# A routed mixture-of-experts stage: tiles transposed in place in three row buffers, gathered one group ahead

## What was changed

- Three homes for routed tiles instead of two: `zin[0]`, `zin[1]`, and `marks` with `ranks`. A tile is transposed where it lies, in place, and split from there; there is no `turned` copy any more. `HOMES` says which tile lives where.
- The first two or three tiles of a group (`EARLY`: 3, 3, 2) are gathered one group ahead, the others when their home comes free, that is when the tile in it has been split (`zh_set`, `zl_set`), not when it has been transposed.
- VectorE transposes tiles 0 and 1 of the next group before the last `gate_up` of the current one, tile 2 (where early) after it, and splits these before its first result of the window. The last tile of a group of four is transposed and split ahead of half 4, the last one of the smallest group ahead of half 3.
- The second products alternate between `ps2` and `psT` (two banks each) from shared group 8 on, not in the routed stage alone.
- The token lists in DRAM are set in contiguous runs for each partition, and free slots hold one value, T, instead of T plus the partition.

```diff
--- before.py
+++ after.py
...
+    HOMES = (0, 1, 2, 0, 1, 2, 0, 2, 1, 2)
+    EARLY = (3, 3, 2)
...
-        turned = [marks[:, 0:PAIR * C], ranks[:, 0:PAIR * C]]
-        spread = marks[:, PAIR * C:PAIR * C + QUARTERS * TILES].rearrange("p (t r) -> p t r", t=QUARTERS)
+        homes = [[zin[0][:, :]], [zin[1][:, :]], [marks[:, 0:D // 2], ranks[:, 0:D // 2]]]
+        spread = marks[:, D // 2:D // 2 + QUARTERS * TILES].rearrange("p (t r) -> p t r", t=QUARTERS)
...
+        def home_of(grp, t):
+            return HOMES[grp.at + t]
+
+        def quarters_of(grp, t):
+            return -(-tile_rows(grp, t) // SQ)
+
+        def pieces(grp, t):
+
+            found, at = [], 0
+            for area in homes[home_of(grp, t)]:
+                n = min(area.shape[1] // WIDE, quarters_of(grp, t) - at)
+                if n > 0:
+                    found.append((area[:, 0:n * WIDE], at, n))
+                at += n
+            return found
+
+        def quarter_home(grp, t, q):
+
+            area, at, n = [piece for piece in pieces(grp, t) if piece[1] <= q < piece[1] + piece[2]][0]
+            return area[:, (q - at) * WIDE:(q - at + 1) * WIDE]
 
         def gathered(grp, t):
 
-            q = grp.at + t
-            each = 16 * QUARTERS
-            if q % 2 == 0:
-                return PER // 2 * each * (grp.n - 1) + (q // 2 + 1) * each
-            whole = (PER // 2 - 1) * each + 16 * (LAST % P // SQ)
-            return whole * (grp.n - 1) + min((q // 2 + 1) * each, whole)
+            every = [16 * (1 if k == PER - 1 else QUARTERS) * (HOMES[k] == home_of(grp, t)) for k in range(PER)]
+            return sum(every) * (grp.n - 1) + sum(every[:grp.at + t + 1])
+
+        def back_to_same_home(grp, t):
+
+            k = grp.at + t
+            return next(d for d in range(1, PER) if HOMES[(k - d) % PER] == HOMES[k])
+
+        def by_token(z, t, at, n):
+
+            return z[:, :, t * P + at * SQ:t * P + (at + n) * SQ].rearrange("p c (g n) -> p g c n", n=SQ)
+
+        def by_quarter(area, n):
+
+            return area.rearrange("p (g c n) -> p g c n", g=n, c=C)
+
+        def alternates(grp):
+
+            return grp.kind == "routed" or not isinstance(grp.k, int) or grp.k >= LEAD - 1
 
         def down_bank(grp, t):
 
-            return ps2 if grp.kind == "shared" or slot_at(grp, t) == 0 else psT
+            return psT if alternates(grp) and slot_at(grp, t) == 1 else ps2
...
-            return (0, 0, 3, 4)[t] if grp.kind == "shared" else t * halves // UNITS[grp.i]
+            if grp.kind == "shared":
+                return (0, 0, 3, 4)[t]
+            return (0, 0, 0, 4)[t] if EARLY[grp.i] == 3 else (0, 0, 3)[t]
 
         def window(prev, nxt):
 
             halves = [("half", t, b) for t in range(prev.nt) for b in range(2)] if prev else []
-            what, tiles = "tile", nxt.nt if nxt else 0
-            if nxt and nxt.kind == "routed":
-                what, tiles = "unit", UNITS[nxt.i]
             order = []
             for a in range(max(len(halves), 1)):
-                order += [(what, t, None) for t in range(tiles) if turn_at(nxt, t, len(halves)) == a]
+                tiles = [t for t in range(nxt.nt if nxt else 0) if turn_at(nxt, t, len(halves)) == a]
+                late = [t for t in range(nxt.nt if nxt else 0) if turn_at(nxt, t, len(halves)) == a + 1]
+                order += [("tile", t, None) for t in tiles]
                 order += halves[a:a + 1]
+                if nxt and nxt.kind == "routed":
+                    order += [("turn", t, None) for t in late if t >= EARLY[nxt.i]]
...
-                sp.dma_start(list_of[n][0:whole * P, :].rearrange("(a p) c -> p a c", p=P),
+                sp.dma_start(list_of[n][0:whole * P, :].rearrange("(p a) c -> p a c", p=P),
...
-            nc.gpsimd.iota(tokens[:, :], [[0, TILES]], base=T, channel_multiplier=1).then_inc(list_made, 1)
+            nc.gpsimd.memset(lists[0][:, :, 0], float(T)).then_inc(list_made, 1)
...
-            nc.gpsimd.iota(tokens[:, :], [[slots % P, E], [0, PER]], base=0, channel_multiplier=1).then_inc(list_made, 1)
...
-            nc.gpsimd.tensor_tensor(nobody[:, :], lists[0][:, :, 0], nobody[:, :], ALU.subtract).then_inc(merged, 1)
+            nc.gpsimd.tensor_scalar(merged_at[:, :], lists[0][:, :, 0], -float(T), 0.0, ALU.add, ALU.max).then_inc(merged, 1)
             pool.wait_ge(merged, 3)
-            nc.gpsimd.tensor_scalar(nobody[:, :], nobody[:, :], 0.0, float(T + P - 1), ALU.max, ALU.min).then_inc(merged, 1)
+            nc.gpsimd.tensor_scalar(merged_at[:, :], merged_at[:, :], float(T + P - 1), None, ALU.min).then_inc(merged, 1)
             pool.wait_ge(merged, 4)
-            nc.gpsimd.tensor_copy(tokens[:, :], nobody[:, :]).then_inc(merged, 1)
+            nc.gpsimd.tensor_copy(tokens[:, :], merged_at[:, :]).then_inc(merged, 1)
...
-                s = slot_at(grp, t)
-                if isinstance(r, int) and r < 2:
-                    pool.wait_ge(zh_set, H + (r - 1))
-                    pool.wait_ge(zl_set, H + (r - 1))
+                s = home_of(grp, t)
+                if isinstance(r, int) and r < 3:
+                    if r < 2:
+                        pool.wait_ge(zh_set, H + (r - 1))
+                        pool.wait_ge(zl_set, H + (r - 1))
                 else:
-                    pool.wait_ge(z_turned, r - 1)
+                    d = back_to_same_home(grp, t)
+                    pool.wait_ge(zh_set, (grp.tile + t) - (d - 1))
+                    pool.wait_ge(zl_set, (grp.tile + t) - (d - 1))
                 pool.sem_inc(passed, 1)
                 nc.gpsimd.tensor_copy(get_i[s][:, :], quads[:, :, bass.ds(r, 1)].rearrange("p a b -> p (a b)")).then_inc(got, 1)
                 pool.wait_ge(got, r + 1)
                 pool.sem_inc(passed, 1)
-                for q in range(-(-tile_rows(grp, t) // SQ)):
-                    nc.gpsimd.indirect_dma_start(zin[s][:, q * WIDE:(q + 1) * WIDE], None, z_quads,
+                for q in range(quarters_of(grp, t)):
+                    nc.gpsimd.indirect_dma_start(quarter_home(grp, t, q), None, z_quads,
...
-                for t in range(2, ahead.nt if ahead else 0):
+                for t in range(EARLY[ahead.i] if ahead else 0, ahead.nt if ahead else 0):
                     gather(ahead, t)
                 for t in range(back.nt if back else 0):
                     scatter(back, t)
-                for t in range(2 if beyond else 0):
+                for t in range(EARLY[beyond.i] if beyond else 0):
...
+            def split_turned(grp, t):
+
+                act.wait_ge(z_turned, PER * (grp.n - 1) + (grp.at + t + 1))
+                for area, at, n in pieces(grp, t):
+                    last = nc.scalar.activation(by_token(zh, t, at, n), by_quarter(area, n), ACT.Copy)
+                last.then_inc(zh_set, 1)
...
+            def turn(grp, t):
+
+                dve.wait_ge(z_got[home_of(grp, t)], gathered(grp, t))
+                for area, at, n in pieces(grp, t):
+                    last = nc.vector.transpose(area, area)
+                last.then_inc(z_turned, 1)
+
+            def split_turned(grp, t):
+
+                dve.wait_ge(zh_set, grp.tile + (t + 1))
+                for area, at, n in pieces(grp, t):
+                    last = nc.vector.tensor_tensor(by_token(zl, t, at, n), by_quarter(area, n),
+                                                   by_token(zh, t, at, n).bitcast(F32), ALU.subtract)
+                last.then_inc(zl_set, 1)
...
-                        turn_unit(nxt, 0)
-                        turn_unit(nxt, 1)
+                        turn(nxt, 0)
+                        turn(nxt, 1)
                     gate_up(cur, j)
                     low(cur, j)
                     if turning and 1 <= j <= 2:
@@ -1994,13 +1995,16 @@
                         dve.wait_ge(gate, 1)
                 if cur.kind == "routed" and isinstance(cur.n, int) and cur.n == 1 and cur.i == 1:
                     weights_listed()
+                if quartered and EARLY[nxt.i] == 3:
+                    turn(nxt, 2)
                 for what, t, half in window(prev, nxt):
-                    if what == "tile":
-                        split(nxt, t)
-                    elif what == "unit":
-                        low_of_unit(nxt, t)
-                        if t + 2 < UNITS[nxt.i]:
-                            turn_unit(nxt, t + 2)
+                    if what == "turn":
+                        turn(nxt, t)
+                    elif what == "tile":
+                        if nxt.kind == "shared":
+                            split(nxt, t)
+                        else:
+                            split_turned(nxt, t)
...
-                apart = grp.kind == "routed" and not (isinstance(grp.n, int) and grp.n == 1 and grp.at + t < 2)
+                apart = grp.kind == "routed" or (alternates(grp) and t > 0)
...
-                if cur.kind == "shared":
-                    pe.wait_ge(zh_set, cur.tile + cur.nt)
```

(77 more changed lines are left out.)

## The program it belongs to

```python
x = x + tanh(g_xattn) * conv_stage(ctx, ctx, layernorm(x))
# second stage, on flat_x = layernorm(x) with T = 8192 tokens, E_r = 7, capacity = T // 7 = 1170
shared_sum = ffn(flat_x, shared_w1, shared_w2)              # ffn(x) = (x1 * silu(x2)) @ w2, [x1, x2] = x @ w1
aff = sigmoid(flat_x @ gate_w + expert_bias)
mask = top 2 experts of each token
sel_idx = top `capacity` tokens of each expert by where(mask, aff, -1)
inp = flat_x[sel_idx]                                       # gather of 1170 rows for each expert
out = ffn(inp, routed_w1[e], routed_w2[e])
routed_sum = zeros.at[sel_idx].add(out * w)                 # scatter-add
x = x + tanh(g_ffn) * (shared_sum + routed_sum)
```

## Where the time went without the edit

| | |
|---|---|
| time, median of 3 (lowest to highest) | 4161.5 us (4155.12 to 4163.09) |
| the profiled execution, its own time | 4157.57 us |
| its span in the profile | 4155.8 us |
| TensorE busy, share of the span | 4055.6 us (98%) |
| VectorE, ScalarE, GpSimd busy | 2590.4 (62%), 1964.5 (47%), 1451.8 (35%) us |
| mean granted TensorE clock | 0.991 |

### Profiler output for the unedited kernel

How to read it: one execution, slowest core, us unless ns; L and a number is a source line. 1 busy time by engine, 2 the same in 40 slices (tenths; PEclk the granted TensorE clock), 3 DMA queues, 4 the chain that set the end, 5 groups by cost and what they waited for, 6 DMA issues and landing times.

```text
span 4155.8 us, 71591 instructions
## 1 busy us (share of the span) xinstructions
PE 4055.6 (98%) x25370; PEld 3685.7 (89%) x25370; DVE 2590.4 (62%) x3116; ACT 1964.5 (47%) x2643; POOL 1451.8 (35%) x1471
## 2 busy tenths in 40 slices
PE   8999999999999999998899999999999999999998
PEld 7999999999999999997788788878897888888987
DVE  8999999999999999996444432222334434433442
ACT  7888888888888888874111111111112212221220
POOL 2444444444444444441000034541223423433341
PEclk9999999999999999999999999999999999999999
DMA  7888988888898888889232325233534534544433
GB/s 194 218 222 216 222 217 224 216 224 219 216 222 217 222 217 223 217 222 137 82 112 71 117 67 140 78 106 84 142 95 99 116 77 102 107 91 107 94 87 48
DMA packets 283515, 632.29 MB, mean 152 GB/s; under 512 B 49275, under 2 KB 115291, under 8 KB 283385
## 3 DMA queue, kind: packets, MB, share of 16 engines
q1 hardware_dynamic: 222504, 414.05, 33.6%
q0 software_dynamic: 60880, 216.44, 28.9%
HBM read 311.44 MB, written 170.16 MB: 116 GB/s over the span
## 4 chain that ended last, share of the span: by engine, by line
PE 44%; DMA 2%; issue 2%; DVE 2%; SPq 1%; POOL 1%; ACT 1%; DVEq 0%; POOLq 0%; ACTq 0%
PE mem_acc L2027 11%; PE mem_acc L2029 11%; PE mem_acc L2028 11%; PE moe_ps L2046 3%; PE moe_ps L2047 3%; PE moe_ps L2048 3%; PE moe_psT L2047 1%; PE moe_psT L2048 1%; PE moe_psT L2046 1%; SPq L1452 1%; POOL moe_zin L1584 1%; DMA out<-moe_y,moe_add_i 1%; DMA moe_y<-out 1%; DMA out<-moe_y 1%; DVE moe_zl L1910 0%
## 5 line engine op out<-in xcount | busy, mean ns | idle before, releaser
L2027 PE MATMUL mem_acc<-moe_zh,moe_w1h 128*128 128x512 f32 (+2 forms) x2336 | 854.7, 366 | 38.0 <-DVE moe_zl L1932 19.7
L2028 PE MATMUL mem_acc<-moe_zl,moe_w1h 128*128 128x512 f32 (+2 forms) x2336 | 850.2, 364 | 0.0
L2029 PE MATMUL mem_acc<-moe_zh,moe_w1l 128*128 128x512 f32 (+2 forms) x2336 | 849.4, 364 | 0.0
L909 PE MATMUL mem_acc<-att_kv_hi,att_tz_hi 128*128 128x288 f32 x2560 | 767.3, 300 | 19.9 <-DVE att_pick L848 18.0
L911 PE MATMUL mem_acc<-att_kv_hi,att_tz_lo 128*128 128x288 f32 x2560 | 755.9, 295 | 0.0
L910 PE MATMUL mem_acc<-att_kv_lo,att_tz_hi 128*128 128x288 f32 x2560 | 755.6, 295 | 0.0
L1939 DVE TENSOR_TENSOR moe_hid<-mem_acc,moe_act_s 128x512 f32<-128x512 f32 (+2 forms) x148 | 91.7, 619 | 836.3 <-PE mem_acc L2029 728.2
L2027 PEld LDWEIGHTS mem_acc<-moe_zh,moe_w1h 128*128 128x128 f32 x2336 | 445.6, 191 | 99.8 <-issue 42.7
L909 PEld LDWEIGHTS mem_acc<-att_kv_hi,att_tz_hi 128*128 128x128 f32 x2560 | 481.7, 188 | 32.1 <-DVE att_pick L848 18.0
L2029 PEld LDWEIGHTS mem_acc<-moe_zh,moe_w1l 128*128 128x128 f32 x2336 | 445.3, 191 | 58.1
L2028 PEld LDWEIGHTS mem_acc<-moe_zl,moe_w1h 128*128 128x128 f32 x2336 | 445.8, 191 | 56.7 <-issue 0.2
(11 more groups left out here) (235 smaller groups left out, 8678.8 us busy)
## 6 DMA issues: line engine op xcount, KB each, us to landing
att_kv_lo<-att_kv POOLq DMA_DIRECT2D x126, 1152.0 KB, 9.7
att_kT<-in_cT SPq DMA_DIRECT2D x64, 512.0 KB, 6.4
att_xn<-in_x SPq DMA_DIRECT2D x64, 512.0 KB, 8.1
out<-att_x SPq DMA_DIRECT2D x64, 512.0 KB, 7.1
z_d<-att_z SPq DMA_DIRECT2D x64, 512.0 KB, 6.0
zT_d<-att_zT SPq DMA_DIRECT2D x64, 512.0 KB, 8.5
moe_y<-out SPq DMA_DIRECT2D x128, 256.0 KB
out<-moe_y SPq DMA_DIRECT2D x128, 256.0 KB
```

The lines of the kernel that those rows point to most:

```text
L909: nc.tensor.matmul(acc, w_hi[:, cols], x_hi, start=start, stop=False, skip_group_check=True)
L2027: nc.tensor.matmul(acc, w1h[j][:, c, b, :], zh[:, c, 0:w], start=(c == 0), stop=False)
L2028: nc.tensor.matmul(acc, w1h[j][:, c, b, :], zl[:, c, 0:w], start=False, stop=False)
L2029: last = nc.tensor.matmul(acc, w1l[j][:, c, b, :], zh[:, c, 0:w], start=False, stop=(c == C - 1))
```

## Measured

Change in run time: -1.6%.

| | before | changed |
|---|---|---|
| median (lowest to highest) | 4162.3 us (4155.12 to 4163.34) | 4091.76 us (4088.76 to 4100.51) |
| ratio, 95% interval | | 0.9838 (0.9819 to 0.9856) |
| profiled execution, its span | 4157.57, 4155.8 us | 4100.51, 4098.7 us |
| TensorE busy | 4055.6 us | 4040.9 us |
| mean granted TensorE clock | 0.991 | 0.997 |

(The kernel before has one more execution here than in the table further up.) In a second series it took 4092.55 us (4088.29 to 4093.69), against 4161.65 us of the kernel before beside it: ratio 0.9834 (0.9821 to 0.9848).

A forecast was written before the change was run, and what follows sets the result against it. TensorE was taken to bound the second stage, so only its waits and clock losses could be won: 16 + 7.5 + 8 = 31.5 us, to 4130 us, 8 times in 10 between 4110 and 4150 us.

The forecast's parts named there:

- 16 us less waiting at the changes of expert: Second stage, six changes of expert: splitting the last tile before the blocked result removes about 16 of TensorE's 28.7 us waiting.
- 7.5 us of clock there: At the six changes of expert: the shorter stop gives back about half of the clock's 15 us, 7.5 us.
- 8 us from four banks in the shared stage: Shared stage: four banks remove about 8 of the 10.0 us that second products wait for a result, in 13 waits.
- List writes lie off the path: Token list writes, and the smaller number of units, were taken to lie off the path and added nothing to the sum.
- The cause of the waits at the changes of expert: Order on VectorE: the last `zl` stands behind a result that waits for the scatter of its buffer; 28.7 us of waits.
- the wait that was thought to be left: At each of the six changes of expert TensorE, idle for 4.97 us before, would still wait some 2 us.
- The chain that makes it: Last tile: transpose about 1.4 us on VectorE, 1.2 on ScalarE, split 1.3 on VectorE; ends near 3310 instead of 3312.6.
- Half of 15 us: Lower granted clock around six changes of expert costs perhaps 15 us; the shorter stop returns about half, 7.5 us.
- The strongest case against the forecast: Three whole-tile gathers on GpSimd make the fourth late; VectorE stands behind it, wait near 5 us, clock drops stay: 4165 us.

## Review

### Why the prediction was wrong: a wait outside the rows that were read

The prediction was 4130 us, the sum of 16 us less waiting at the changes of expert, 7.5 us of clock there and 8 us from four banks in the shared stage. The changed kernel takes 4091.76 us against 4162.3 us before, 70.5 us less and not 31.5. The gain has three main parts: some 34 us at the changes of expert, where VectorE now prepares the last tile ahead of the result that waits for a scatter, 20 us from the list fills, and 12 us from the four banks. Another 3.3 us lie behind the last matmul (from its start to the end of the span 13.5 us before, 10.2 after); what makes them was not separated.

**"List writes lie off the path" was the step that failed: 0 us forecast, 20.2 us measured.** With the strided fills put back alone, the changed kernel took 4111.93 us, inside the forecast range; with the list part alone, the kernel before took 4139.56 us against 4159.77. Each list was filled by a DMA of 8-byte runs. The DMA that SyncE issued right behind each one held its queue for 18.95 and 16.76 us (0.72 and 0.57 us with contiguous runs), while the DMA engines, full, moved 13 GB/s. So the load of the shared `w2` went out at 1964.89 us and not at about 1952. ScalarE waited 25.12 us for it; VectorE, which works in order, waited 24.76 us for ScalarE and could not make its next count, and TensorE waited 16.2 us for the count. Between 1965 and 1985 us it was busy for 4.28 us, at a granted clock of 0.68. The page of the profile counts 16,132 packets fewer after the change, about what two lists of 8192 runs in place of 128 make. The Trainium skill, "DMA: Bandwidth & Descriptors", section "Rules for kernel authors", says of a strided or non-contiguous last dimension that it "Lowers to one descriptor per element", and advises to rearrange it to be contiguous. Here the strided pieces were entries of two 4-byte numbers and not single elements; the packet count agrees with one packet for each such entry. The fault was in the reading: TensorE's waits were summed from 2000 us on, and the one wait of 16.2 us before that names a routing count of VectorE as its releaser, which looks like arithmetic. Followed back, to VectorE's own wait, to ScalarE's and then to SyncE's queue, it ends at the fill.

**The cause of the waits at the changes of expert was right.** The last `zl` stood behind a result that waited for the scatter of its buffer. With only the place of that split moved ahead, the kernel before took 4141.18 us, 18.6 us less, and one such wait was 2.24 us instead of 4.97. With only the last tile's transpose and split moved back behind the result, the changed kernel took 4141.9 us, 50.1 us more, with waits up to 7.7 us, although its three homes and early gathers stayed.

**The sizes there were too small, and the step is the wait that was thought to be left.** It was put at some 2 us for each change of expert; the six stretches show 6.9 us idle in all, 1.15 each, so 21.5 us of waiting went and not 16. The chain that makes it had been put at 4.4 us, from the start of the last tile's transpose to the end of its split (3305.6 to 3310 us). At one change it took 3.6 us: 1.25 us to transpose the whole tile, 1.06 us for the high part and 1.23 us for the low part, where 1.4, 1.2 and 1.3 had been worked out. With order alone, where the last tile is still two halves with a result of 0.75 us between them, it took 4.4 us.

The clock follows from the wait. Half of 15 us was to come back, 7.5 us; the clock had cost the matmuls 13.6 us before and cost them 1.6 us after, so 12.0 us came back. That the 15 us were near 13.6 was partly luck: they were read from 20 us around a change, in which the low clock also covers idle time. And "half" was right for a wait of 2 us: with order alone, where the six waits were 1.6 to 2.4 us, 6.7 of the 13.6 us were still lost. The loss went nearly whole only because the waits of the change are shorter still, 0.1 to 1.5 us in five of the six; the sixth, of 2.33 us, has the lower clock behind it (0.91 over 20 us). Waiting and clock together make 33.5 us against the 23.5 forecast, and the time between two matmuls that both kernels run is 33.4 us shorter (35.1 us in the second profile). The Trainium skill, "TensorE: Matmul & The Clock Gate", section "HAM oscillation — how this bites in real kernels", tells of the same pattern, a wait for data after which the next burst of matmuls starts throttled; the trace agrees in kind, with 0.83 to 0.91 in the six stretches before.

**The four banks were right in kind, 8 us forecast and 12.3 us measured**: with the shared groups back on two banks alone the changed kernel took 4104.84 us against 4092.55 us beside it. Waiting for results rose from 3.4 to 10.9 us, near what was forecast, and most of the rest is again the clock (0.91 in two stretches of 20 us, behind waits of 2.1 us each), which the forecast had at nothing there.

**The strongest case against the forecast did not come about.** It had the fourth tile's gather late behind three others on GpSimd, with the wait staying near 5 us. The transpose of that tile started at 3279.31 us, behind a DMA wait of 2.07 us, some 2.6 us before the second products ended, much as before the change (2.5 us). Waits longer than 5 us came only with transpose and split put behind the result, and there VectorE waited 7.64 us for the scatter, not for a gather.

Open: what part of the routed gain beyond the order (12 to 13 us between the two matmuls) belongs to whole tiles, to the third home and to the earlier gathers each. The chain of 3.6 us in place of 4.4 speaks for the whole tiles, but the three parts were not separated.

### What to carry to other kernels

Sum the waits of the bounding engine over the whole stage, the first microseconds too, and follow a long one back through every engine to a DMA's issue; a fill of many small runs costs those that are queued behind it. When VectorE works in order, place what the bounding engine needs next ahead of whatever waits for a buffer. Where waits of a few microseconds come with a lower granted clock, count the clock's loss as a second price, but only over the time in which the engine works, and expect it to go in steps: here half of it was left at waits of about 2 us, and almost none at waits of about 1.

### What the runs showed of the hardware

- A DMA of 64 KB in 8-byte runs did not hold SyncE itself (0.65 us), but the next DMA, of 1 KB, held it for 18.95 us; with the same fill in contiguous runs that next issue took 0.72 us. In four such cases it was 16.76 to 20.50 us.
- From 2000 us to the last matmul, in the eight profiles, each wait of TensorE of 2.0 us or more (2.02 to 7.71 us) was followed by the lower of its two clock levels, and none of 1.97 us or less was. One of 2.24 us gave 0.91 over 20 us, one of 1.50 us left 1.00.
- The clock can fall while TensorE still waits: over a wait of 4.97 us its mean was 0.72.
- A transpose of 128x1024 fp32 in place, in 32x32 blocks, took 1.25 us, against 0.71 us for half of it from one buffer to another.
